# A residual pair network on 64 images: all adds on VectorE, a new order of steps, the last ten stores by SyncE

**Profile.** One profiled execution on the slowest core, in us unless ns is written; L12 is line 12 of the kernel. 1 busy time (PEld: TensorE's weight loads), 2 busy tenths in 40 slices (PEclk: granted clock), 3 DMA queues, 4 the chain that ended last, 5 costly groups with the idle time before them and its releaser, 6 DMA issues.

```text
span 1295.1 us, 19256 instructions
## 1 busy us (share of the span) xinstructions
PE 1055.0 (81%) x4917; PEld 663.4 (51%) x4917; DVE 1122.9 (87%) x642; ACT 984.8 (76%) x1729; POOL 928.2 (72%) x1604
## 2 busy tenths in 40 slices
PE   2798888879878888878887887788878878888885
PEld 2555555545555554555554554455545545554552
DVE  4699999988888888888988898889888988899885
ACT  4798888877877778778777787787777877777772
POOL 0688877776777767777777677677776777777774
PEclk9999999998999898899899899988998999899897
DMA  9999999999999999999999999999999999999977
GB/s 351 425 364 422 431 430 430 431 432 429 429 429 430 431 431 430 430 429 431 429 426 420 414 425 423 422 413 412 426 429 421 422 428 421 416 418 425 425 309 321
DMA packets 38640, 539.28 MB, mean 416 GB/s; under 512 B 4454, under 2 KB 5734, under 8 KB 5734
## 3 DMA queue, kind: packets, MB, share of 16 engines
q1 hardware_dynamic: 19911, 270.61, 50.3%
q10 hardware_dynamic: 18711, 268.45, 48.6%
HBM read 270.60 MB, written 268.44 MB: 416 GB/s over the span
## 4 chain that ended last, share of the span: by engine, by line
DMA 63%; POOL 14%; issue 8%; ACT 7%; PE 5%; ACTq 1%; DVE 1%; SPq 1%; POOLq 0%; DVEq 0%
DMA out_dram<-img 39%; DMA img<-x_dram 24%; ACT junk L442 5%; POOL h L604 3%; POOL h L616 3%; POOL img L651 2%; POOL rest L635 2%; POOL stack L644 2%; PE l_ps L343 1%; PE up_ps L363 1%; POOL nb_sum L626 1%; PE small_ps L317 1%; ACT h L471 1%; DVE img L258 1%; ACT high L491 1%
## 5 line engine op out<-in xcount | busy, mean ns | idle before, releaser
L258 DVE SCALAR_TENSOR_TENSOR img<-img,bias_sb,up_ps 128x1024 f32<-128x1024 f32 x448 | 554.9, 1276 | 144.6 <-PE up_ps L363 144.3
L240 DVE TENSOR_REDUCE block_sum<-img 128x64 f32<-128x4096 f32 x128 | 564.8, 4412 | 17.5 <-DMA img<-x_dram 17.5
L442 ACT ACTIVATE junk<-img,shift 128x2048 bf16<-128x2048 f32 x256 | 511.5, 1998 | 14.5 <-ACT shift L432 4.1
L363 PE MATMUL up_ps<-up_sb,stack 120*128 120x512 bf16 x1024 | 312.5, 399 | 63.0 <-POOL stack L644 51.6
L616 POOL TENSOR_TENSOR h<-h 128x256 f32<-128x256 f32 (+2 forms) x384 | 193.3, 503 | 180.7 <-ACT h L480 160.6
L334 PE MATMUL l_ps<-h,w_sb 128*128 128x288 f32 x1024 | 282.4, 419 | 27.7 <-ACT h L471 27.4
L334 PEld LDWEIGHTS l_ps<-h,w_sb 128*128 128x128 f32 x1024 | 186.1, 191 | 121.9 <-issue 43.5
L604 POOL TENSOR_TENSOR h<-neigh,centre 128x192 f32<-128x192 f32 x384 | 207.0, 575 | 9.2 <-ACT neigh L463 8.8
L374 PE MATMUL shift_ps<-up_sb 120*128 120x510 bf16 x693 | 200.6, 395 | 0.0
L363 PEld LDWEIGHTS up_ps<-up_sb,stack 120*128 120x128 bf16 x1024 | 86.2, 107 | 157.3 <-issue 88.7
L343 PE MATMUL l_ps<-w_sb,nb_sum 128*120 128x256 f32 x512 | 151.0, 448 | 11.8 <-POOL nb_sum L626 11.7
(11 more groups left out here) (29 smaller groups left out, 805.9 us busy)
## 6 DMA issues: line engine op xcount, KB each, us to landing
img<-x_dram SPq DMA_DIRECT2D x128, 2048.0 KB, 17.2
out_dram<-img ACTq DMA_DIRECT2D x128, 2048.0 KB, 25.5
up_sb<-up_w_dram SPq DMA_DIRECT2D x1, 960.0 KB, 17.8
w_sb<-w_dram SPq DMA_DIRECT2D x1, 512.0 KB, 13.4
w_sb<-w_dram SPq DMA_DIRECT2D x2, 256.0 KB, 13.7
group_sb<-group_w_dram SPq DMA_DIRECT2D x1, 128.0 KB, 2.5
bias_sb<-biases_dram ACTq DMA_DIRECT2D x1, 3.0 KB, 2.3
part_sb<-part_w_dram ACTq DMA_DIRECT2D x1, 0.9 KB, 8.4
```

The lines of the kernel that those rows point to most:

```text
L240: nc.vector.tensor_reduce(block_sum[:, slot(c), t, :].rearrange("p (a b) -> p a b", a=GRID), img[:, slot(c), t, :].rearrange("p (a r b s) ...
L258: nc.vector.scalar_tensor_tensor(out=pix, in0=pix, scalar=b3_sb[:, t:t + 1], in1=up_ps[:, q % 2, :], op0=ALU.add, op1=ALU.add).then_inc(ad ...
L363: mm = nc.tensor.matmul(up_ps[:, q % 2, b * 512:(b + 1) * 512], stack[:, half * C + t * P:half * C + (t + 1) * P], up_sb[:, pix:pix + 512] ...
L442: nc.scalar.activation(junk[:], img[:, slot(c), t, part * SQ:(part + 1) * SQ], ACT.Square, bias=shift64[:, slot(c), t:t + 1], scale=-64.0, ...
```

**Starting point.**

| | before |
|---|---|
| time, median of 3 runs | 1294.89 us (1292.7 to 1294.96) |
| profiled execution: time / span | 1296.96 us / 1295.1 us |
| VectorE (DVE) busy | 1122.9 us (87%) |
| TensorE (PE) busy | 1055.0 us (81%) |
| ScalarE (ACT) busy | 984.8 us (76%) |
| GpSimd (POOL) busy | 928.2 us (72%) |
| moved by DMA | 539.28 MB, mean 416 GB/s |
| mean granted TensorE clock | 0.945 |

**Computes.**

```python
x = x + conv(_gn(x), w1, b1, w2, b2, w3, b3)      # x: 64 images, 256 x 64 x 64, float32
def conv(features, ...):
    fs = features.reshape(B, Cc, 8, H // 8, 8, W // 8).mean(axis=(3, 5))     # 8 x 8 blocks
    pairs = concat([centre, each of 9 neighbours], axis=-1)                  # 64 positions x 9
    h = relu(pairs @ w1 + b1)
    h = relu(h @ w2 + b2)
    agg = (h @ w3 + b3).mean(axis=2)                                         # over the 9
    return resize(agg, (B, Cc, 64, 64), method='bilinear')
```

**Change tried.** VectorE adds all eight chunks; ScalarE's copy (`lift`) and GpSimd's add (`join`) are no longer called. The first layer's weight and the second image are loaded ahead of the other weights, and each engine waits only for the constants that it reads. In TensorE's step `keep_clock` matmuls move: four groups become five. The last five images' ten halves are stored by SyncE, behind the last loads, and not by ScalarE.

```diff
-        BY_POOL = (0,)
+        BY_POOL = ()
...
             for t in range(CT):
                 load((None, 0), t)
+            sp.dma_start(w1_sb[:], w1.rearrange("(t p) h -> p t h", p=P)).then_inc(w1_in, 16)
+            for t in range(CT):
+                load((None, 1), t)
             n = 0
             for dst, src in (
-                (w1_sb[:], w1.rearrange("(t p) h -> p t h", p=P)),
                 (w2_sb[:], w2.rearrange("(t p) h -> p t h", p=P)),
                 (w3_sb[:], w3.rearrange("(t p) h -> p t h", p=P)),
                 (up_sb[:], up_w),
             ):
...
-            for k in range(1, RING):
+            for k in range(2, RING):
...
             for k in range(B - RING, B):
                 for t in range(CT):
+                    last = NCH * (t + 1) - 1
+                    if joins_to(last) > joins_to(last - NCH):
+                        sp.wait_ge(joined, k * JOINS + joins_to(last))
+                    sp.wait_ge(added, k * ADDS + adds_to(last))
+                    sp.dma_start(out_v[k * CT + t], img[:, k % RING, t, :]).then_inc(store_done[k % RING][t], 16)
...
-                    dve.wait_ge(weights_in, 16 * WEIGHT_DMAS)
+                    dve.wait_ge(consts_in, 16 * 2)
...
                 if exists(c, -1):
+                    add(shifted(c, -1), 0)
                     add(shifted(c, -1), 1)
...
-                        pe.wait_ge(weights_in, 16 * WEIGHT_DMAS)
+                        pe.wait_ge(w1_in, 16)
...
                 if q == 0:
+                    if not later(c):
+                        pe.wait_ge(weights_in, 16 * (WEIGHT_DMAS - 3))
...
                     upsample(shifted(c, -1), 2)
                 if exists(c):
+                    keep_clock(c, 1, 3)
+                if exists(c, -1):
+                    upsample(shifted(c, -1), 3)
+                if exists(c):
                     keep_clock(c, 3, 3)
-                if exists(c, -1):
-                    upsample(shifted(c, -1), 3)
...
                     last_layer(c, 1)
+                    keep_clock(c, 3, 5)
...
             def store(c, t):
 
+                if c[0] is None and c[1] >= B - RING:
+                    return
...
-                if exists(c, -1):
-                    lift(shifted(c, -1), 0)
...
-                if exists(c, -1):
-                    join(shifted(c, -1), 0)
```

More of the change, by code:

```diff
@@ L112, in conv_preact_program @@
         weights_in = sem("weights_in")
+        w1_in = sem("w1_in")
+        consts_in = sem("consts_in")
         consts_set = sem("consts_set")
@@ L211, in _ @@
                 n += 1
-            assert n == WEIGHT_DMAS - 2
-            for k in range(1, RING):
+            assert n == WEIGHT_DMAS - 3
+            for k in range(2, RING):
                 for t in range(CT):
@@ L228, in _ @@
             steps(sp, step, 4)
+            for k in range(B - RING, B):
+                for t in range(CT):
+                    last = NCH * (t + 1) - 1
[3 more added lines that the diff above has]
+                    sp.dma_start(out_v[k * CT + t], img[:, k % RING, t, :]).then_inc(store_done[k % RING][t], 16)
             for k in range(B - RING, B):
@@ L390, in step @@
                 if exists(c):
-                    keep_clock(c, 3, 3)
+                    keep_clock(c, 1, 3)
                 if exists(c, -1):
                     upsample(shifted(c, -1), 3)
+                if exists(c):
+                    keep_clock(c, 3, 3)
                 if exists(c, 1):
@@ L425, in _ @@
         def _(act):
-            act.dma_start(bias_sb[:], biases).then_inc(weights_in, 16)
-            act.dma_start(part_sb[:], part_w).then_inc(weights_in, 16)
+            act.dma_start(bias_sb[:], biases).then_inc(consts_in, 16)
+            act.dma_start(part_sb[:], part_w).then_inc(consts_in, 16)
             def read_shift(c, t):
@@ L467, in relu1 @@
                 if not later(c) and m == 0:
-                    act.wait_ge(weights_in, 16 * WEIGHT_DMAS)
+                    act.wait_ge(consts_in, 16 * 2)
                 act.wait_ge(pairs_made, num(c) * HT + m + 1)
@@ L662, in step @@
                     pair_sums(c)
-                if exists(c, -1):
-                    join(shifted(c, -1), 0)
-                if exists(c):
                     fold(c, 0)
```

**Predicted.** The prediction took data transfers, at some 430 GB/s, to bound the middle, with gains only at the two ends. Minus 3 us at the start and minus 2 us at the end took 1294.9 to about 1290 us, range 1283.5 to 1296.

**After the run.** The edit hardly moved the run time (-0.33%).

| | before | after |
|---|---|---|
| time, median of 20 runs each | 1295.72 us (1292.7 to 1300.75) | 1291.64 us (1289.17 to 1294.83) |
| ratio, 95% interval | | 0.9967 [0.9958, 0.9976] |
| profiled span | 1295.1 us | 1290.7 us |
| VectorE busy | 1122.9 us (87%) | 1189.0 us (92%) |
| ScalarE / GpSimd busy | 984.8 / 928.2 us | 931.4 / 779.3 us |

The account below looks back on a forecast made before the run.

Parts of the forecast that it names:

- The start, forecast at 3 us: First layer: earlier load ends TensorE's wait for the second image's first half; first image stored about 3 us sooner, minus 3 us.
- Most of the gap in the third slice closes: Third slice of 32.4 us: transfers at 364 GB/s instead of 430, about 5 us, mostly recovered by the earlier start.
- The middle, forecast at no change: Middle of the run: VectorE's 64 more adds, 79 us, stay hidden behind transfers, as do the ScalarE and GpSimd steps removed.
- The forecast step of 18.8 us for VectorE: Middle: VectorE needs 18.8 us per image with the added work, under the 19.6 us for moving one image's 8.4 MB.
- The end, forecast at 2 us: Last images: missing ScalarE waits and earlier loads give back a little more than VectorE's extra add costs, minus 2 us.
- the forecast's reason, that the loads land sooner: End of the run: moving ten stores behind the last loads lets those loads land sooner; no separate size given.
- The strongest way to the other side: Middle: VectorE's 18.8 us plus waits for TensorE exceeds transfers by some 0.3 us, 60 times, about 1310 us; slower: 0.11.

**Why the prediction was right.**

The change makes the kernel faster by 0.33%, about 4 us (1295.72 to 1291.64 us). The main cause is the start: the second image and the first layer's weight are loaded ahead of the other weights. The kernel before with that alone took 1292.68 us against 1296.47 us, a ratio of 0.9977 [0.996, 0.9993]. In three pairs of kernels that differ by the start alone the ratio to the kernel before fell by 0.23% (to 0.9977), by 0.27% (with eight adds on VectorE, from 0.999 to 0.9963) and by 0.17% (with all else changed, from 0.9984 to 0.9967). A second, smaller cause is the last image's chain, which no longer goes through ScalarE's copy and GpSimd's add: in pairs of profiled kernels that differ by the adds alone it is 0.7 to 1.0 us shorter, while by time the eight adds alone, 0.999 [0.997, 1.001], are not clear of no gain. The two together, without the rest of the change, took 1291.21 us against 1296.75 us, a ratio of 0.9963 [0.9951, 0.9976], as much as the whole change.

Eight kernels were profiled, with the parts of the change alone and together; four of them have the new start.

- **The time.** Forecast were 1290 us, 5 us less than before, with 3 us from the start and 2 us from the end. That was right in direction and size; for the end the reasons were in part others than those given, so its 2 us are partly luck.
- **The start, forecast at 3 us.** TensorE had stood until 27.2 us for the second image's load, with the first image's input ready at 24.4 us; the first layer now starts at 24.35 us instead of 27.66 us, and the first store leaves at 53.58 us instead of 57.42. The other weights had not held it: the last of them had landed at 22.5 us (issued at 4.67 us, landed 17.8 us later). In the changed kernel it lands at 32.3 us (9.37 plus 22.9), so the first layer's wait for its own weight alone belongs to the gain. The middle, bound by transfers at up to 432 GB/s, carries most of this to the end: the first store leaves 3.5 us sooner on average with the new start, and the last load is issued 2.8 us sooner (1226.0 to 1229.1 us in the four kernels with the new start, 1230.0 to 1230.8 us in the four with the old one). "Most of the gap in the third slice closes" was too much: it went from 364 to 393 GB/s, less than half of the way to 430.
- **The middle, forecast at no change.** The 64 more adds were priced at 79 us and measured 69.1 us, and VectorE's waits for TensorE's upsampling fell by 70.5 us. From the first store to the last load's issue it took 1173.4 us before and 1175.0 us after, and between 1172.5 and 1175.0 us in all eight kernels, with seven adds or eight. The forecast step of 18.8 us for VectorE was near: where the transfers do not bind, it was 18.5 us.
- **The end, forecast at 2 us.** The profile has 2.2 us: 1.5 from the last load's issue to the last image's second block sum (17.7 to 16.2 us) and 0.7 from there to the end (46.6 to 45.9 us). The forecast charged the eighth add 1.2 us per step and let the missing waits and the earlier loads pay for it. In the last chain the sum is a gain: the profiled kernels with eight adds on VectorE take 45.6 to 45.9 us from the last block sum to the end, those with seven 46.6 to 46.9 us. The last image's upsampling starts 28.5 us after that block sum and not 29.4 (1273.28 less 1244.80, 1277.87 less 1248.50). VectorE's adds then begin with the first chunk, 0.6 us later, where they began with the second, 1.1 us later; its eight adds take 9.7 us there and the seven took 9.2 us.
- **The last ten stores by SyncE, and TensorE's new order.** In the kernel before, these alone took 1293.94 us against 1296.75 us, a ratio of 0.9982 [0.9971, 0.9992], though nothing clear of noise had been expected of them alone: the stretch from the last load's issue to the last block sum fell from 17.7 to 15.1 us. There the last load had been waited for, and without ScalarE's stores beside it it landed after 9.1 us instead of 17.4. In the changed kernel the forecast's reason, that the loads land sooner, holds (9.0 us) but shortens nothing: with ScalarE's stores put back it landed after 14.9 us, still 0.5 us before it was needed, and the stretch took 16.3 us beside 16.2. VectorE with eight adds sets the last two steps of the changed kernel, at 18.5 us each, and not the load. With the old order of `keep_clock` as well the stretch took 17.8 us, at a mean granted clock of 0.81 and not 1.00. How much all this is worth in the whole stays open: with ScalarE's stores put back the ratio was 0.9977 [0.9964, 0.999], with the old order as well 0.9963, with both parts 0.9967, so between nothing and some 1 us. The start, the adds and this part gave 0.23%, 0.10% and 0.18% alone, which adds up to 0.51%, and all together 0.33%; the intervals are too wide to say by time alone that they take from each other.

The strongest way to the other side, VectorE becoming the bound all along at about 1310 us, did not come: the middle goes at 19.8 us per image (stores 21 to 113 of the kernel after, 238.77 to 1147.60 us, over 46 images), which is more than VectorE's 18.5 us.

**What to carry to other kernels.**

Where transfers bind the middle, look for gains at the two ends: how early the first store leaves, and how long the chain is from the last load's landing to the last store. An order of the first loads that lets the first image through a few microseconds sooner is carried for the most part through a long transfer-bound middle (2.8 of 3.5 us here). Stores that are ready can stand back behind the last loads, which then land sooner (after 9 us and not 15 to 17); that can give something where the last load is waited for, as in the kernel before, and gave nothing that shows where an engine set the last steps.

**What the runs showed that was not expected.**

- A kernel that is bound by transfers on the whole is bound by its engines for its first ten images. The first loads run ahead by the ring, and until the backlog is used up the steps go at the engines' own pace: 17.8 us per image before (stores 1 to 21, 57.42 to 235.84 us) and 18.5 us after (53.58 to 238.77 us). So at 239 us the changed kernel was 2.9 us behind, and at its 113th store 3.4 us ahead (1147.60 against 1150.96): the backlog absorbed the slower steps.
- Idle transfers near the end need not cost anything. At 1225 to 1230 us they were 0.34 busy in the changed kernel and 1.03 before, as SyncE held ready stores behind the last load; the work was made up between 1240 and 1275 us, while the last image was still being computed.
- One fall of TensorE's clock near the end cost about 1.6 us, as much as a part of this change gave. In the three kernels in which it fell between the last load's issue and the last block sum, to 0.50 while TensorE waited 0.46 to 2.29 us for a load, the last layer's eight matmuls took 3.62 us; at full clock they took 1.93 to 1.99 us.
